# Top-p attention: marks in a buffer of their own, straight-line tiles, a tie branch in step one, a shorter fine search

### What is the reference?

```python
def _top_p_attention(X, W1, W2, W3):
    q = X @ W1.T @ W2.T
    k = X @ W3.T
    logits = q @ k.T / TAU                      # 4096 x 4096
    probs = jax.nn.softmax(logits, axis=-1)
    idx = jnp.argsort(-probs, axis=-1)
    sp = jnp.take_along_axis(probs, idx, axis=-1)
    cs = jnp.cumsum(sp, axis=-1)
    keep_sorted = cs - sp < TOP_P               # 0.9; ties by position
    mask = zeros.at[rows, idx].set(keep_sorted)
    A = probs * mask
    return A / jnp.maximum(A.sum(-1, keepdims=True), 1e-12)

for n in range(2):
    A = _top_p_attention(Xa, W1, W2, W3)
    Xf = R @ Xf
    Xa = A @ Xa
    Z = Z + Xf @ U1[n].T + Xa @ U2[n].T
```

### Which lines change?

Marks go to a new buffer, so that the logit copy waits for its own engine's exponential alone; ScalarE copies the logits of tile t+2, then takes the exponential of tile t+1, then copies the transposes of tile t. TensorE makes the logits of tile t+2 before it adds up the count of tile t. The loops over tiles are unrolled. In step one the bookkeeping of ties and the match-replace are replaced by a test for ties and a second branch. Looking for the next tile's candidates starts with the first round of the bisection and leaves a few over. The fine search starts from the coarse one's result and runs 14 rounds. The selector constant is loaded in the three stages that use it, and not at the start.

```diff
-FINE = 44
+COARSE = 14
+FINE = 14
...
+def tied_rows(dve, chain, r, k, g, run):
+    at = run[:, 1:N + 1]
+    chain.step(dve.tensor_scalar(g, k, r["EDGE"], 2.0 ** 60, ALU.subtract, ALU.mult))
+    chain.step(dve.tensor_scalar(at, g, 0.0, r["EDGE"], ALU.is_equal, ALU.mult))
+    chain.step(dve.tensor_copy(run[:, 0:1], r["OVER"]))
+    chain.step(dve.tensor_tensor_scan(at, at, at, r["OVER"], ALU.add, ALU.max))
+    chain.step(dve.scalar_tensor_tensor(g, run[:, 0:N], r["NEED"], g, ALU.subtract, ALU.is_lt))
+    chain.step(dve.scalar_tensor_tensor(k, g, 1.0, k, ALU.mult, ALU.mult, accum_out=r["KEPT"]))
...
     def finely():
-        chain.step(dve.memset(r["TRIAL"], 0.5))
-        chain.step(dve.memset(r["STEP"], 0.5))
+        chain.step(dve.tensor_scalar(r["STEP"], r["TRIAL"], 2.0 * WIDTH / 2 ** COARSE, None, ALU.mult))
...
-    UNAIDED = 4
-    AHEAD = 2
+    AHEAD = GROUPS // 32
+    LEFT = 6 * AHEAD
...
+        marked = st.sb("marked", [P, N])
...
-            def tiles(eng, each):
-                with eng.Fori(0, NT // 2 - 1) as i:
-                    for s in range(2):
-                        each(i * 2 + s, s, False)
-                for s in range(2):
-                    each(NT - 2 + s, s, True)
+            def tiles(each):
+                for t in range(NT):
+                    each(t, t % 2, t + 2 >= NT)
...
                 def each(t, s, end):   # TensorE
-                    count_all(t, s)
                     if not end:
                         logits(t + 2, s)
+                    count_all(t, s)
                     weigh(t, s)
...
                 def copies(t, s):      # ScalarE
-                    act.wait_ge(logit_free, t + 1)
+                    if t >= 2:
+                        act.wait_ge(exp_ready, t - 1)
...
                 def each(t, s, end):   # ScalarE
                     if not end:
                         copies(t + 2, s)
+                    if t + 1 < NT:
+                        exps(t + 1, 1 - s)
                     turn(t, s)
-                    if not end:
-                        exps(t + 2, s)
...
+                    if failed is None:     # step one
+                        chain.step(dve.scalar_tensor_tensor(cscr[:, :], cexps[s], r["EDGE"], cexps[s],
+                                                            ALU.is_ge, ALU.mult, accum_out=r["MASS"]))
+                        chain.step(dve.tensor_scalar(flags[:, 2:3], r["MASS"], r["EDGE"], r["NEED"],
+                                                     ALU.subtract, ALU.is_ge))
+                    else:
+                        kept_ties(r, s)    # as before
...
-                    k, g = prob[s][:, :], logit[s][:, :]
+                    k, g = prob[s][:, :], marked[:, :]
...
+                    def ties():
+                        tied_rows(dve, chain, r, k, g, run)
+                    def no_ties():
+                        chain.step(dve.scalar_tensor_tensor(k, k, r["EDGE"], k, ALU.is_ge, ALU.mult,
+                                                            accum_out=r["KEPT"]))
+                    def edge_known():
+                        dve.sem_inc(round_step, 5 * FINE)
+                        chain.branches(fails > 0, ties, no_ties, passed)
+                    if failed is None:
+                        chain.branches(fails > N - 1, whole, edge_known, passed)
+                    else:
+                        chain.branches(fails > P, whole, candidates, passed)
-                    chain.branches(fails > cap, whole, candidates, passed)
...
-        with Stage(nc, "f1r") as s1:   # and likewise in the two other stages that use it
+            wr, sel = s1.sb("wr", [P, 8]), s1.sb("sel", [16, 16 * P])
```

More of the change, by code:

```diff
@@ L463, in find_edge @@
     chain.step(dve.scalar_tensor_tensor(scratch, value, r["EDGE"], value, ALU.is_gt, ALU.mult, accum_out=r["OVER"]))
+def tied_rows(dve, chain, r, k, g, run):
[6 more added lines that the diff above has]
+    chain.step(dve.scalar_tensor_tensor(k, g, 1.0, k, ALU.mult, ALU.mult, accum_out=r["KEPT"]))
 def whole_rows(dve, chain, rounds, turn, r, k, g, run, eights, flag, need_i, passed, round_step):
     scratch = run[:, 0:N]
-    bisect(dve, chain, r, k, scratch, 14, passed)
+    bisect(dve, chain, r, k, scratch, COARSE, passed)
     find_edge(dve, chain, r, k, scratch, eights, r["SUM"], passed)
@@ L502, in edge_found, with top_p_attention @@
         dve.sem_inc(round_step, 5 * FINE)
[L503 to L509, removed]
+        tied_rows(dve, chain, r, k, g, run)
     chain.branches(of[0] + of[1] + of[2] + of[3] > 7, finely, edge_found, passed)
-def top_p_attention(nc, name, qT, kT, xa, out, ident, chunk, coarse, cap, failed):
+def top_p_attention(nc, name, qT, kT, xa, out, ident, chunk, coarse, failed):
     GROUPS = N // chunk
@@ L533, in top_p_attention @@
     SEG, CSEG = N // SEGS, CAND // SEGS
-    UNAIDED = 4
-    AHEAD = 2
+    AHEAD = GROUPS // 32
+    LEFT = 6 * AHEAD
+    MANY = float(N)
     with Stage(nc, name) as st:
@@ L547, in top_p_attention @@
         cscr = st.sb("cscr", [P, CAND])
-        equal = st.sb("equal", [P, CAND])
-        crun = st.sb("crun", [P, CAND + 1])
+        crun, equal = run[:, 0:CAND + 1], run[:, 2 * CAND:3 * CAND]
         keep = st.sb("keep", [P, SEGS, TOP])
@@ L576, in top_p_attention @@
         round_step = st.sem("round_step")
-        logit_free = st.sem("logit_free")
         passed = st.sem("passed")
         with nc.Block() as block:
-            def tiles(eng, each):
-                with eng.Fori(0, NT // 2 - 1) as i:
-                    for s in range(2):
-                        each(i * 2 + s, s, False)
-                for s in range(2):
-                    each(NT - 2 + s, s, True)
+            def tiles(each):
+                for t in range(NT):
+                    each(t, t % 2, t + 2 >= NT)
             @block.gpsimd
             def _(pool):
[L591 to L595, removed]
+                for t in range(NT):
+                    if t >= 2:
+                        pool.wait_ge(q_used, t - 1)
+                    pool.tensor_copy(q[t % 2][:, :], qT[:, t * P:(t + 1) * P]).then_inc(q_ready, 1)
             @block.tensor
@@ L647, in _ @@
                 logits(1, 1)
-                tiles(pe, each)
+                tiles(each)
             @block.scalar
@@ L671, in turn @@
                                        ACT.Copy).then_inc(turned_taken, 1)
-                act.sem_inc(logit_free, 2)
                 act.sem_inc(acc_ready, 1)
@@ L678, in each @@
                         copies(t + 2, s)
+                    if t + 1 < NT:
+                        exps(t + 1, 1 - s)
                     turn(t, s)
-                    if not end:
-                        exps(t + 2, s)
                 for t in range(2):
                     copies(t, t)
-                for t in range(2):
-                    exps(t, t)
-                tiles(act, each)
+                exps(0, 0)
+                tiles(each)
             @block.vector
@@ L701, in logits_there, with some @@
                     dve.sem_inc(passed, 1)
-                def some(finding, n):
+                def some(finding, n, found):
                     def issue():
                         for _ in range(n):
-                            if next(finding, None) is None:
-                                break
+                            if found[0] + LEFT < GROUPS:
+                                next(finding)
+                                found[0] += 1
                     return issue
@@ L723, in search @@
                     r = row[s]
+                    found = [0]
                     def between(n):
[L726 to L730, removed]
+                        return some(finding, AHEAD, found) if finding is not None else None
+                    if finding is not None:
+                        logits_there(t + 1)
                     dve.wait_ge(exp_ready, t + 1)
@@ L734, in search, with kept_ties @@
                     find_edge(dve, chain, r, cexps[s], cscr[:, :], eights, r["ALL"], passed)
-                    same, before = equal[:, :], crun[:, 0:CAND]
+                    if failed is None:
[5 more added lines that the diff above has]
+                        kept_ties(r, s)
+                    chain.step(dve.tensor_scalar(flags[:, 0:1], r["MASS"], r["NEED"], None, ALU.is_lt))
+                    chain.step(dve.tensor_reduce(flags[:, 1:2], cexp[s][:, :, TOP - 1], axis=AX.X, op=ALU.max))
+                    chain.step(dve.scalar_tensor_tensor(r["FAIL"], flags[:, 1:2], r["EDGE"], flags[:, 0:1],
+                                                        ALU.is_ge, ALU.max))
+                    if failed is None:
+                        chain.step(dve.scalar_tensor_tensor(count[:, :], r["FAIL"], MANY, flags[:, 2:3],
+                                                            ALU.mult, ALU.add))
+                    else:
```

(65 more changed lines are left out.)

### What does the profiler show before the change?

One profiled execution on the slowest core, in us unless ns is written; L12 is line 12 of the kernel. 1 busy time (PEld: TensorE's weight loads), 2 busy tenths in 40 slices (PEclk: granted clock), 3 DMA queues, 4 the chain that ended last, 5 costly groups with the idle time before them and its releaser, 6 DMA issues. The chain is left out here.

```text
span 9380.5 us, 72696 instructions
## 1 busy us (share of the span) xinstructions
PE 6431.7 (69%) x20922; PEld 3108.5 (33%) x20922; DVE 5015.9 (53%) x11960; ACT 2032.9 (22%) x2355; POOL 93.4 (1%) x150
## 2 busy tenths in 40 slices
PE   4696666665555555401777797997945896989888
PEld 2243443443333333301342223332411333534342
DVE  3404777775887778697228711444048896230022
ACT  2202332332222222200000154222022333000023
POOL 0000000000000000000000000000000000000000
PEclk9896666666666666655776798999966777889989
DMA  8870000000000000000420000000700000017600
GB/s 275 308 286 1 1 1 1 1 1 1 1 1 1 1 1 1 1 0 11 179 110 18 1 1 20 0 0 11 278 0 0 0 0 10 0 70 273 238 0 9
DMA packets 98657, 495.06 MB, mean 53 GB/s; under 512 B 6953, under 2 KB 8763, under 8 KB 76604
## 3 DMA queue, kind: packets, MB, share of 16 engines
q1 hardware_dynamic: 95972, 485.37, 13.9%
q10 hardware_dynamic: 2280, 5.74, 0.2%
HBM read 488.99 MB, written 2.10 MB: 52 GB/s over the span
## 5 line engine op out<-in xcount | busy, mean ns | idle before, releaser
L604 PE MATMUL b0a_lg<-b0q_kT,b0a_q 64*128 64x512 f32 x1024 | 915.3, 1073 | 522.4 <-ACT b0a_logit L656 517.2
L604 PEld LDWEIGHTS b0a_lg<-b0q_kT,b0a_q 64*128 64x128 f32 x1024 | 319.2, 326 | 1029.0 <-ACT b0a_logit L656 612.2
L631 PE MATMUL b0a_acc<-b_xa,b0a_probT 128*128 128x128 f32 x4096 | 610.0, 300 | 0.0
L697 DVE MAX8 b0a_cand<-b0a_logit 128x8 f32<-128x64 f32 (+1 forms) x3072 | 582.2, 237 | 34.6 <-ACT b0a_logit L656 27.2
L443 DVE SCALAR_TENSOR_TENSOR b0a_cscr<-b0a_cexp,b0a_small 128x512 f32<-128x512 f32 (+1 forms) x832 | 515.1, 619 | 153.5 <-ACT b0a_logit L656 137.5
L631 PEld LDWEIGHTS b0a_acc<-b_xa,b0a_probT 128*128 128x128 f32 x4096 | 563.6, 214 | 15.3 <-ACT b0a_probT L670 15.3
L612 PE MATMUL b0a_acc<-b0a_ones,b0a_count 128*1 128x1 f32 x128 | 12.1, 164 | 716.7 <-DVEq L756 716.7
L656 ACT ACTIVATE b0a_logit<-b0a_lg 128x1024 f32<-128x1024 f32 x256 | 255.6, 1023 | 936.2 <-DVEq L785 573.8
L619 PE MATMUL b0a_tr<-net_ident,b0a_prob 128*128 128x128 f32 x2048 | 375.1, 323 | 75.3 <-DVEq L784 54.4
L670 ACT ACTIVATE b0a_probT<-b0a_tr 128x512 f32<-128x512 f32 x512 | 305.8, 597 | 488.2 <-PE b0a_tr L619 488.2
L1552 PE MATMUL g2s_y_ps<-g2s_hc,net_ident 128*128 128x512 f32 x512 | 368.1, 872 | 57.7 <-DVE g2s_hc L1623 57.7
(11 more groups left out here) (608 smaller groups left out, 10166.1 us busy)
## 6 DMA issues: line engine op xcount, KB each, us to landing
rs_a<-in_adj_n SPq DMA_DIRECT2D x32, 2048.0 KB, 19.8
rs_b<-in_adj_t SPq DMA_DIRECT2D x32, 2048.0 KB, 22.8
b0g_slot<-in_adj_t SPq DMA_DIRECT2D x32, 2048.0 KB, 7.8
g1a_slot<-in_adj_t SPq DMA_DIRECT2D x32, 2048.0 KB, 7.9
g2g_slot<-in_adj_t SPq DMA_DIRECT2D x32, 2048.0 KB, 7.8
g3a_slot<-in_adj_n SPq DMA_DIRECT2D x32, 2048.0 KB, 7.9
g3c_slot<-in_adj_t SPq DMA_DIRECT2D x32, 2048.0 KB, 7.9
net_x<-in_x SPq DMA_DIRECT2D x2, 2048.0 KB
```

What stands on the lines that cost most here:

```text
L604: last = pe.matmul(lg[:, c // 2 % 2, c % 2 * CH:(c % 2 + 1) * CH], q[s][:, :], kT[:, c * CH:(c + 1) * CH], start=True, stop=True)
L631: last = pe.matmul(acc[s], probT[:, n * P:(n + 1) * P], xa[:, n, :], start=n == 0, stop=n == NT - 1)
L697: yield dve.max(cand[s][:, c, :], logit[s][:, c * chunk:(c + 1) * chunk])
```

### What were the times without the change?

| what | value |
|---|---|
| time, median of 3 runs | 9387.29 us (9384.0 to 9397.29) |
| the profiled execution | 9382.19 us, span 9380.5 us |
| TensorE busy, granted clock over the span | 6431.7 us (69%), 0.758 |
| VectorE busy | 5015.9 us (53%) |
| ScalarE busy | 2032.9 us (22%) |
| VectorE line 443, the candidates' bisection pass, x832 | 515.1 us busy, 153.5 us idle before it, 137.5 us of that ended by ScalarE's logit copy |
| VectorE line 775, match-replace, x256 | 306.6 us, 1.209 us each |
| VectorE line 781, mask over 4096 columns, x64 | 287.0 us, 4.485 us each |
| TensorE line 944, waiting for VectorE's search of the failed rows | 381.6 us idle |

### Faster or slower?

Change in run time: -8.3%.

The changed kernel took 8607.34 us (median of 4 runs, 8581.9 to 8648.44) where the kernel before took 9385.65 us: a ratio of 0.9174, 95% interval 0.9137 to 0.9211. The profiled executions differ by 775 us of span. TensorE's granted clock over the span rose from 0.758 to 0.801.

What follows compares the result with a forecast made beforehand. VectorE was taken to set the pace, with step one's changed tile bound by TensorE and VectorE in turn. Savings of 140 us (step one), 120 us (step two) and 172 us (fine search) made 432 us: 8955 us, 8 in 10 between 8870 and 9070.

Steps and rivals of the forecast that it cites:

- VectorE's own sum: Step one: without waits on logits and loop, four match-replaces and most tie bookkeeping, VectorE would need about 31 us a tile.
- The step that failed: Step one: logits ahead of the count put it 28.5 us after the marks; tile 38.5 us, saving 140 us over 32.
- The branches: Step one, behind the count: VectorE's branch stays at 3.7 us and a second nested branch adds an estimated 1.5 us.
- Step two: VectorE's search outlasts TensorE's 28 us; only waits go (logits 1.5, loop 1.6, small 0.6 us): 120 us over 32 tiles.
- The failed rows: Fine search, serial: 14 rounds instead of 44, each a 4.5 us pass plus about 1.2 us of small steps, saving 172 us.
- The tie test: Step one: firing in nearly every tile would add about 25 us on each of 32, ending near 9750 us; given little chance.

### Why was the prediction wrong?

The forecast was 8955 us, a gain of 432 us; the gain was 778 us. The direction was right. Most of what was missing, 300 of 346 us, lies in step one, where 140 us was forecast and 440 us came.

The main cause of the measured outcome: VectorE's serial chain sets the period of a tile, and the change shortened it by 14.2 us on each tile of step one (42.79 to 28.58 us) and 5.5 us on each of step two (51.07 to 45.57 us). Of step one's 14.2 us, 7.8 us is work taken off VectorE (its busy time over 31 tiles fell from 992.1 to 749.0 us) and the rest is time in which it had stood still; step two's 5.5 us is all of that second kind. TensorE's logits, 7.1 us a tile where they had been 14.4 us, stayed out of the way, with about 1.3 us of room in step one; 30 fewer rounds of the fine search at 5.71 us added 171 us. Parts put back alone show what the chain is made of. The old treatment of ties brought 6.79 us of step one back and nothing of step two. VectorE's loops brought back 3.48 and 2.64 us. The old order, with marks in the logit buffer, brought back 5.29 and 2.63 us, logits at half the clock included; what the order costs without the clock was not run.

**VectorE's own sum** was nearly right. It was reckoned that without its waits on logits, the loop's return, the match-replaces and the tie bookkeeping it would need about 31 us a tile in step one. It needed 28.6: the reckoning left the branch at 3.7 us, and it fell to 2.0 us, which is 1.7 of the 2.4 us.

**The step that failed** is the one that then made TensorE the bound: "the next logits, two halves of 7.2 us, ahead of the count", so that the count would come 28.5 us after the marks and a tile take 38.5 us. The 7.2 us was a duration of the kernel before, where each half followed a wait of 7 us or more and ran at a granted clock of 0.50. The change puts the logits right behind the weighing (the transposes of the masked probabilities and their products with the features), and there the clock was 1.00: both halves took 7.13 us together, and the count came 21.2 us after the mask ended (1214.84 to 1236.00 us). The Trainium skill, page "TensorE: Matmul & The Clock Gate", Part 1, says that the throttled state is the default and that activity releases it. The trace agrees, with 0.50 behind a wait and 1.00 behind 13 us of matmuls.

With the logits made twice, so that they took 14.0 us, step one's tile took 34.16 us: TensorE's chain, as reckoned, does bind at that length. So the step's logic held and its duration did not: logits of 14.4 us stood in the sum, 7.1 us were measured, and the run with 14.0 us prices the difference at 5.58 us a tile. That its 34.2 us is not 38.5 is mostly the branch, 3.7 and 1.5 us in the sum against 2.0 us measured. The sum also has a small slip: its terms, 28.5, 3.7, 1.5 and 4.5 us, add up to 38.2.

**The branches** were taken over at 3.7 us, with 1.5 us for a second one. In the changed kernel's straight code the wait at one branch was mostly 1.4 us in step two, and mostly 1.6 us for both in step one. The trace of the kernel before had a hint: its last tile of step one stands outside the loop, and its branch took 1.43 us. With VectorE's loops put back, step one's branches took 3.8 us again and step two's 2.5 us. The Trainium skill, page "Runtime: NRT & Kernel Launch", "Instruction fetch mechanics", says that a taken branch to code that is not at hand makes the engine wait for a fetch, and names this as one reason to prefer unrolled code. That VectorE's waits with no visible releaser take mostly two values, about 1.4 and 3.7 us, fits. So does what the instruction queue q14 moved in a whole execution: 2.69 MB before, 1.66 MB in the changed kernel, and 2.61 MB with nothing but VectorE's loops put back. No run here shows that a given branch waited for a fetch.

**Step two** was forecast at 120 us and gave 171. The mechanism was right (only waits go), and the waits that it named, on logits, at the loop's return and a small one, had been 113 us in the kernel before. What it left out is the branch, which fell by 2.0 us a tile (115.4 to 50.3 us over 32 tiles), 65 us, somewhat more than the 51 us that were missing.

**The failed rows** were forecast at 172 us and gave 171: a serial loop, priced by its rows.

**The tie test** fired in no tile, where it had been argued that it would seldom fire: all 32 masks of step one were the single pass.

### What carries over to other kernels?

A duration on TensorE belongs to the place where it was read. When a change moves matmuls from behind a wait to right behind other matmuls, look up the granted clock at the old place and at a place like the new one before putting the old duration into the sum. When one engine's serial chain sets the period, price each thing taken off it, waits at branches and loop returns included, and look whether two waits overlap: the shorter hides in the longer, and removing one alone gives less than its row.

### What did the runs show of the hardware that had not been expected?

The same eight logits matmuls took 7.19 us at a clock of 0.50 and half of that at 1.00, with only the work ahead of them changed. A wait at a branch on a loaded value took mostly about 1.4 us or 3.7 us for the same source line, and in a loop of two tiles one tile could have the one and its neighbour the other.
